# One list of expert blocks in the last network: sent rows carry residual, gate and token number, and the expert stage writes the output

## The diff under test

The three lists become one, with 92 blocks. A row of the list is 260 numbers wide: the normalised row, the residual row with the shared network's result added, the token's number and its gate. The send takes its positions from where they were computed, 108 rows at a time, after the shared network's result is there. The expert stage multiplies by the gate and adds the residual in one instruction, and scatters each block's rows to the output by token number; rows that hold no token carry a number beyond the end, and are dropped. The combining stage is gone. The blanking in `mix0` writes the wider list.

```diff
-        self.blocks = -(-(B * R * k // 128 + experts) // 4) * 4
+        self.blocks = -(-(B * TOK * k // 128 + experts) // 4) * 4
...
         experts(nc, g, d, f, r)
-        after(nc, g, d, f, r)
...
# scatter, SyncE
+                sp.wait_ge(s_clear, V)
                 for i in range(B):
+                    j = i % V
                     wait(sp, s_in, NC * (i - 1))
                     sp.dma_start(xnT[i % U][:], d["xnT"][i]).then_inc(s_xnT[i % U], 16)
                     sp.dma_start(r.w[:, i * share:(i + 1) * share], d["exp" + str(f.layer)][:, i * share:(i + 1) * share]).then_inc(r.s_w, 16)
-                    wait(sp, s_posall, i + 1)
-                    sp.dma_start(pos_out[:, i * R:(i + 1) * R, :].rearrange("t p k -> p t k"), tile_of(r.pos, i), allow_slow_non_contiguous=(K == 1)).then_inc(s_pos_out, 16)
-                    while tiles < NF and (tiles + 1) * 128 <= (i + 1) * R:
-                        j, n = tiles % V, tiles // V
-                        sp.wait_ge(s_pos_out, 16 * (i + 1))
-                        wait(sp, s_freed[j], 16 * TT * K * n)
-                        rows = slice(tiles * 128, tiles * 128 + 128)
-                        sp.dma_start(xr[j][:], d["xf"][:, rows, :].rearrange("t p e -> p t e")).then_inc(s_xr[j], 16)
-                        sp.dma_start(pr[j][:], pos_out[:, rows, :].rearrange("t p k -> p t k"), allow_slow_non_contiguous=(K == 1)).then_inc(s_xr[j], 16)
-                        tiles += 1
+                    wait(sp, s_freed[j], 16 * TT * (i // V))
+                    sp.dma_start(rows[j][:, :, 0:D], d["xf"][:, i * R:(i + 1) * R, :].rearrange("t p e -> p t e")).then_inc(s_xr[j], 16)
# scatter, GpSimd
+                for i in range(B):
+                    j = i % V
+                    pool.wait_ge(s_xr[j], 16 * (i // V + 1))
+                    pool.wait_ge(s_posall, i + 1)
+                    pool.wait_ge(s_h, i + 1)
+                    pool.wait_ge(s_named, 2 * i + 2)
+                    for t in range(TT):
+                        pool.indirect_dma_start(xs, bass.IndirectOffsetOnAxis(ap=r.pos[:, i * TT + t, :], axis=0),
+                                                rows[j][:, t, :], None).then_inc(s_freed[j], 16)
# scatter, VectorE
+                        row = rows[a.i % V]
+                        wait(dve, s_freed[a.i % V], 16 * TT * (a.i // V))
+                        nc.vector.tensor_copy(row[:, :, 2 * D:2 * D + 1], ids[:, a.i * TT:(a.i + 1) * TT].unsqueeze(2)).then_inc(s_named, 1)
+                        nc.vector.tensor_copy(row[:, :, 2 * D + 1:2 * D + 2], tile_of(r.top, a.i)[:, :, 0:1]).then_inc(s_named, 1)
                         wait(dve, s_down, a.i + 1)
-                        nc.vector.tensor_tensor(tile_of(g.h, a.i), psY[0:R, 0:TT * D].rearrange("p (t e) -> p t e", t=TT), tile_of(g.h, a.i),
+                        nc.vector.tensor_tensor(row[:, :, D:2 * D], psY[0:R, 0:TT * D].rearrange("p (t e) -> p t e", t=TT), tile_of(g.h, a.i),
                                                 ALU.add).then_inc(s_h, 1)
# experts
-    U = 4
+    U = 8
...
-            for t in range(TT):
-                turns(eng, U, lag_max, lambda m, j: body(t, t * N, m, j), N)
+            turns(eng, U, lag_max, lambda m, j: body(0, 0, m, j), N)
...
-                        wait(sp, s_xturn, freed(base, a))
-                        sp.dma_start(x[a.j][:], xs[t][bass.ds(a.i * G * 128, G * 128), :].rearrange("(b p) e -> p b e", p=128)
-                                     ).then_inc(s_x[a.j], 16)
+                        wait(sp, s_y, freed(base, a))
+                        sp.dma_start(x[a.j][:], xs[a.i * 128:(a.i + 1) * 128, :]).then_inc(s_x[a.j], 16)
...
-                        nc.vector.tensor_copy(y[a.j][:].rearrange("p b e -> p (b e)"), psY[:, 0:G * D]).then_inc(s_y, 1)
+                        nc.vector.tensor_copy(to[a.j][:], x[a.j][:, 2 * D:2 * D + 1]).then_inc(s_to, 1)
+                        wait(dve, s_down, base + a.i + 1)
+                        nc.vector.scalar_tensor_tensor(y[a.j][:], psY[:, 0:D], x[a.j][:, 2 * D + 1:2 * D + 2], x[a.j][:, D:2 * D],
+                                                       ALU.mult, ALU.add).then_inc(s_y, 1)
...
+                for i in range(N):
+                    j = i % U
+                    pool.wait_ge(s_to, i + 1)
+                    pool.wait_ge(s_y, i + 1)
+                    pool.indirect_dma_start(out, bass.IndirectOffsetOnAxis(ap=to[j][:], axis=0), y[j][:], None,
+                                            bounds_check=NTOK - 1, oob_is_err=False).then_inc(s_y_out[j], 16)
# mix0
-        blank = ph.sb("blank", [128, FFN1.blocks * D])
+        blank = ph.sb("blank", [128, 4, WIDE])
...
-                for xs in d["xs1"]:
-                    act.dma_start(xs.rearrange("(p m) e -> p (m e)", p=128), blank[:]).then_inc(s_blanked, 16)
+                for lo in range(0, FFN1.rows, 512):
+                    act.dma_start(d["xs1"][lo:lo + 512, :].rearrange("(p m) e -> p (m e)", p=128), blank[:].rearrange("p m e -> p (m e)")).then_inc(s_blanked, 16)
```

More of the change, by code:

```diff
@@ L874, in _, with ffn @@
                             shift_of(0, out)
-def ffn(nc, g, d, f, after):
+def ffn(nc, g, d, f):
     with Phase(nc, f"ffn{f.layer}") as own:
@@ L885, in ffn @@
         r.counts = own.sb("counts", [128, TT, f.E])
-        r.expert_row = own.sb("expert_row", [1, TT * f.blocks], I32)
+        r.expert_row = own.sb("expert_row", [1, f.blocks], I32)
         r.w = own.sb("experts", [128, f.E * f.W])
@@ L1111, in lists @@
     with Phase(nc, f"lists{f.layer}") as ph:
-        whole = ph.sb("whole", [128, TT, E], I32)
-        nblk = ph.sb("nblk", [128, TT, E])
-        run = [ph.sb(f"run{n}", [128, TT, pad + E]) for n in range(2)]
+        held = ph.sb("held", [128, E])
+        whole = ph.sb("whole", [128, E], I32)
+        nblk = ph.sb("nblk", [128, E])
+        run = [ph.sb(f"run{n}", [128, pad + E]) for n in range(2)]
         block_no = ph.sb("block_no", [128, chunks])
         below = ph.sb("below", [128, E])
-        owner = ph.sb("owner", [128, TT, chunks])
-        owner_i = ph.sb("owner_i", [128, TT, chunks], I32)
+        owner = ph.sb("owner", [128, chunks])
+        owner_i = ph.sb("owner_i", [128, chunks], I32)
         s_iota, s_step, s_out, s_in = (ph.sem(n) for n in ("iota_set", "step", "table_out", "table_in"))
@@ L1136, in _ @@
                 step(nc.vector.memset(run[1][:], 0.0))
-                step(nc.vector.tensor_scalar(whole[:], r.counts[:], 127.0, None, ALU.add))
+                step(nc.vector.tensor_tensor(held[:], r.counts[:, 0, :], r.counts[:, 1, :], ALU.add))
+                step(nc.vector.tensor_tensor(nblk[:], held[:], r.counts[:, 2, :], ALU.add))
+                step(nc.vector.tensor_scalar(whole[:], nblk[:], 127.0, None, ALU.add))
                 step(nc.vector.tensor_scalar(whole[:], whole[:], 7, None, ALU.logical_shift_right))
@@ L1140, in _ @@
                 step(nc.vector.tensor_scalar(nblk[:], nblk[:], 1.0, None, ALU.max))
-                step(nc.vector.tensor_copy(run[0][:, :, pad:], nblk[:]))
+                step(nc.vector.tensor_copy(run[0][:, pad:], nblk[:]))
                 now, s = 0, 1
                 while s < E:
-                    step(nc.vector.tensor_tensor(run[1 - now][:, :, pad:], run[now][:, :, pad:], run[now][:, :, pad - s:pad + E - s], ALU.add))
+                    step(nc.vector.tensor_tensor(run[1 - now][:, pad:], run[now][:, pad:], run[now][:, pad - s:pad + E - s], ALU.add))
@@ L1146, in _ @@
                     now, s = 1 - now, 2 * s
-                last = run[now][:, :, pad:]
+                last = run[now][:, pad:]
                 step(nc.vector.tensor_tensor(nblk[:], last, nblk[:], ALU.subtract))
-                step(nc.vector.tensor_scalar(r.counts[:], nblk[:], 128.0, None, ALU.mult))
+                step(nc.vector.tensor_scalar(nblk[:], nblk[:], 128.0, None, ALU.mult))
+                step(nc.vector.tensor_tensor(r.counts[:, 2, :], nblk[:], held[:], ALU.add))
+                step(nc.vector.tensor_tensor(r.counts[:, 1, :], nblk[:], r.counts[:, 0, :], ALU.add))
@@ L1151, in _ @@
+                step(nc.vector.tensor_copy(r.counts[:, 0, :], nblk[:]))
                 dve.wait_ge(s_iota, 1)
-                for t in range(TT):
-                    for c in range(chunks):
-                        step(nc.vector.tensor_scalar(below[:], run[now][:, t, pad:], block_no[:, c:c + 1], None, ALU.is_le))
-                        step(nc.vector.tensor_reduce(owner[:, t, c:c + 1], below[:], AX.X, ALU.add))
+                for c in range(chunks):
+                    step(nc.vector.tensor_scalar(below[:], last, block_no[:, c:c + 1], None, ALU.is_le))
+                    step(nc.vector.tensor_reduce(owner[:, c:c + 1], below[:], AX.X, ALU.add))
@@ L1156, in _ @@
                 step(nc.vector.tensor_scalar(owner[:], owner[:], float(E - 1), None, ALU.min))
                 step(nc.vector.tensor_copy(owner_i[:], owner[:]))
+                g.list_steps1 = done[0]
```

(139 more changed lines are left out.)

## What the kernel has to compute

```python
def _L1_ffn_ref(x, gate_w, w1, w2, w3, sw1, sw2):
    E = 8
    K = 1
    D = 128
    I = 512
    xf = x.reshape(-1, D)
    logits = xf @ gate_w.T
    wts, idx = jax.lax.top_k(logits, K)
    wts = jax.nn.softmax(wts, axis=-1)
    comb = jnp.einsum('nke,nk->ne', jax.nn.one_hot(idx, E, dtype=xf.dtype), wts)
    h = jax.nn.silu(jnp.einsum('nd,eid->nei', xf, w1)) * jnp.einsum('nd,eid->nei', xf, w3)
    y = jnp.einsum('nei,edi->nd', h * comb[:, :, None], w2)
    y = y + jax.nn.gelu(xf @ sw1.T, approximate=False) @ sw2.T
    return y.reshape(x.shape)
...
    h = h + _L1_ffn_ref(_layernorm(h, axis=-1), ...)
```

## The kernel as it stood

| what | value |
|---|---|
| time, median of 3 runs | 3423.36 us |
| time of the profiled execution | 3441.58 us |
| span of its profile | 3439.9 us |
| busy: TensorE, VectorE, ScalarE, GpSimd | 2715.0, 2018.0, 1260.4, 1713.0 us |
| first and last load of a normalised image for the shared network (L1219) | 2701.0, 2980.0 us |
| gathers of the last stage (L1530, combine), and the mean of one | 32, 998 ns |
| sends to the lists (L1240), and the mean of one | 81, 959 ns |
| TensorE instructions of the expert stage, 108 blocks (L1407, L1421, L1429, L1439) | 108 + 432 + 432 + 864 |

### Its profile

How to read it: one execution, slowest core, us unless ns; L and a number is a source line. 1 busy time by engine, 2 the same in 40 slices (tenths; PEclk the granted TensorE clock), 3 DMA queues, 4 the chain that set the end, 5 groups by cost and what they waited for, 6 DMA issues and landing times. The chain is left out here.

```text
span 3439.9 us, 59686 instructions
## 1 busy us (share of the span) xinstructions
PE 2715.0 (79%) x16422; PEld 2003.3 (58%) x16422; DVE 2018.0 (59%) x6559; ACT 1260.4 (37%) x2544; POOL 1713.0 (50%) x1951
## 2 busy tenths in 40 slices
PE   6868878888753999999999966667986577599990
PEld 5644545454432888999999852223974355466660
DVE  4766787878761455578868865554558211145551
ACT  1224555555541433444444423223531121122220
POOL 4750577777704764277757777883002122202334
PEclk9987787878876999999999977777985788799995
DMA  6875566776629776566666644332332233311223
GB/s 197 259 204 90 126 150 153 168 171 143 163 81 234 208 212 181 146 180 182 179 169 180 177 147 137 99 99 82 106 90 91 61 80 76 65 41 51 55 57 86
DMA packets 648829, 462.19 MB, mean 134 GB/s; under 512 B 143495, under 2 KB 609105, under 8 KB 647105
## 3 DMA queue, kind: packets, MB, share of 16 engines
q1 hardware_dynamic: 435736, 267.93, 30.5%
q0 software_dynamic: 49696, 95.67, 10.6%
q10 hardware_dynamic: 163080, 94.78, 9.6%
HBM read 245.91 MB, written 212.16 MB: 133 GB/s over the span
## 5 line engine op out<-in xcount | busy, mean ns | idle before, releaser
L2078 POOL DMA_INDIRECT weights_ring<-ys,ffn_pos x448 | 442.2, 987 | 252.9 <-issue 129.9
L595 POOL DMA_INDIRECT xs<-front_rows,front_rpos x448 | 433.8, 968 | 266.3 <-issue 135.8
L796 DVE TENSOR_REDUCE front_negmax<-front_psN 108x1 f32<-108x324 f32 x768 | 328.7, 486 | 152.9 <-PE front_psN L647 148.2
L1847 PE MATMUL exp_psH<-weights_experts,exp_xT 128*128 x1688 | 406.9, 384 | 6.0 <-DVE exp_hid L2014 4.0
L1847 PEld LDWEIGHTS exp_psH<-weights_experts,exp_xT 128*128 128x128 f32 x1688 | 307.8, 192 | 44.8 <-issue 10.2
L722 ACT ACTIVATE front_probs<-front_psS 108x972 f32<-108x972 f32 x256 | 250.9, 980 | 159.3 <-PE front_psS L625 152.9
L2014 DVE TENSOR_TENSOR exp_hid<-exp_hid,exp_psH 128x512 f32<-128x512 f32 x211 | 144.4, 684 | 225.8 <-ACT exp_hid L1899 224.1
L2065 POOL DMA_INDIRECT xs<-weights_ring,ffn_pos x208 | 203.7, 980 | 112.2 <-issue 70.6
L647 PE MATMUL front_psN<-front_k_stack,front_q_stack 96*108 96x324 bf16 x768 | 200.6, 363 | 68.5 <-DVE front_context L835 32.6
L2183 POOL DMA_INDIRECT mix_got<-ys,ffn_pos x208 | 204.5, 983 | 59.2 <-issue 57.0
L1863 PE MATMUL exp_psY<-weights_experts,exp_hidT 128*128 x1688 | 224.8, 276 | 2.4 <-DVE exp_hidT L2019 1.7
(11 more groups left out here) (290 smaller groups left out, 5837.2 us busy)
## 6 DMA issues: line engine op xcount, KB each, us to landing
exp_x<-xs SPq DMA_DIRECT2D x952, 64.0 KB
ys<-exp_y ACTq DMA_DIRECT2D x211, 256.0 KB
emb_patches<-in_patches SPq DMA_DIRECT2D x32, 588.0 KB, 5.9
front_q_stack<-q_scratch SPq DMA_DIRECT2D x192, 81.0 KB
front_k_stack<-k_scratch SPq DMA_DIRECT2D x192, 81.0 KB
weights_experts<-in_exp ACTq DMA_DIRECT2D x8, 1536.0 KB, 8.8
v_scratch<-emb_v SPq DMA_DIRECT2D x32, 324.0 KB
front_v<-v_scratch SPq DMA_DIRECT2D x32, 324.0 KB
```

Source lines behind the costliest of these rows:

```text
L595: pool.indirect_dma_start(d["xs0"][tile.group], bass.IndirectOffsetOnAxis(ap=rpos[j][0:tile.rows, k:k + 1], axis=0), rows[j][0:tile.rows, ...
L796: nc.vector.tensor_reduce(negmax[score % 2][:, t, k:k + 1], psN[0:R, t, 0:TOK], AX.X, ALU.max, negate=True).then_inc(s_max, 1)
L1847: mm = nc.tensor.matmul(psH[a % 2][:, b // 2, (b % 2) * 2 * I:(b % 2 + 1) * 2 * I], xT[a % 2][:, b * 128:(b + 1) * 128], w[:, bass.ds(at[b ...
L2078: pool.indirect_dma_start(got[u % S][0:tile.rows, k, :], None, d["ys0"][t], bass.IndirectOffsetOnAxis(ap=r.pos[0:tile.rows, tile.n, k:k + ...
```

## Timing with the edit

Run time went down by 5.6%.

The changed kernel took 3230.76 us (median of 4 runs, 3225.46 to 3239.57), against 3424.7 us before (median of 4). The ratio is 0.9437, with a 95% interval from 0.9418 to 0.9456. Its profile spans 3231.4 us, 208.5 us less than the profile of before. The medians differ by 193.9 us: the execution of the kernel before that was profiled took 3441.58 us, 17 us more than the median, while the profiled one of the changed kernel took 3233.17.

What follows compares the result with a forecast made beforehand. SyncE's wait for positions was taken to bound sending, and TensorE both the expert stage and sending after the change. Sum: 3423 - 90 - 55 - 72 + 5 = 3211, so about 3210 us, from 3165 to 3260.

Steps and rivals of the forecast that it cites:

- sending: Sending of rows to the lists: an image takes 6.2 us in place of about 9, so 90 us less.
- the experts: Expert blocks: 92 replace 108 at about 3.1 us each and two drains between lists go, about 55 us less.
- the end: Final gathering, about 3362 to 3440 us, gives way to the last scatter's tail, some 5 us: 72 us less.
- what was added: Sent rows twice as wide, blanked list from 7.1 to 12.2 MB, a few small copies: perhaps 5 us more.
- the largest term: The 90 us forecast to be saved while rows are sent to the lists, 32 x 2.8.
- that round trip: While rows are sent, SyncE waits between image loads for positions to land in memory: 169.5 of 220 us.
- The way in which it would have ended slower: Doubled rows make sending slow, an image taking about 13.5 us: near 3435 us in all; chance of slower 0.02.

## Review

### Why the prediction was right, and where it was not

The time forecast was 3210 us, within 3165 to 3260; it came to 3230.76. The main cause of the outcome is the sending stage, which fell from 309.3 to 210.1 us, because SyncE no longer waits for the positions to land in memory and because the positions no longer go there at all. The sum came out partly by luck: sending gave 9 us more than forecast and the experts 3 more, the end gave 8 less, and what was added cost 8 more, so that the terms, 212 us in all, met the 208.5 us between the two profiles. Between the medians lie only 193.9 us: the execution of the kernel before whose profile gave the rows took 3441.58 us, and the forecast subtracts from 3423. That is most of the 21 us by which the time was missed. And the reason given for the largest term was only half of it.

- Sending, forecast 90 us less because SyncE's loads no longer wait for the positions to land in memory: 99.2 us less. An image takes 5.84 us where 6.2 was taken; the granted clock was 1.00, and the first product took 2.60 us in place of 3.87. But "the change drops that round trip" named one cause where there were two. With that wait alone moved two images later in the kernel before, sending fell only to 256.3 us, 53 of the 99. The image loads then landed in 10.9 us in place of the changed kernel's 2.3, later than the 9.0 us by which a load is issued ahead. The other cause is the position traffic, which the forecast put at nothing. With the positions only stored again in the changed kernel, and not waited for until two images later, sending rose from 210.1 to 270.3 us, and with the read back as well to 283.0; with the store waited for at once it took 346.8 us. So the traffic is enough by itself to slow the stage, and the prompt wait costs 77 us on top of it. The wait was not tried without the traffic that it waits for, and that the 46 us left in the kernel before are the traffic's is read from the landing times.
- That traffic could be read in the trace of before: 32907 packets moved 16.78 MB there between 2740 and 2960 us, 18112 of them under 512 B. The Trainium skill, "DMA: Bandwidth & Descriptors", section "Specifications", gives 512 B as the least transfer for line rate, and "Rules for kernel authors" there says that a strided last dimension becomes one descriptor per element. The traces agree: with the store put back alone, 21 stores of 324 positions account for 6804 of the 9486 packets under 512 B, and the core moves 112 GB/s at a DMA share of 0.92, where the changed kernel moves 149 GB/s at 0.52. The small packets take little time themselves, 9 ns each by the median; it is the other packets that take longer, those of the image loads 235 ns on average in place of 74.
- The expert stage, forecast 55 us less for 92 blocks in place of 108 and two drains: 58.2 less. With 108 blocks in the one list it was 50.4 us longer, 3.15 us a block, so TensorE's work per block is the price, full block or empty. The other 7.8 us were not taken apart.
- The end, forecast 72 us less because the final gathering goes and only the tail of the last scatter, some 5 us, replaces it: 63.9 less, from 76.5 to 12.6 us. The gathering is gone as forecast; the tail was mis-sized. The last scatter's issue ends at 3221.25 us, no DMA moves after 3222, and the span ends at 3231.4. The trace of before shows a like gap after GpSimd's last indirect DMA of the sending stage, which ends at 2998.0 us, while the expert stage's first loads go out at 3007.31:

```profile
2997.06 0.96 POOL L1240 DMA_INDIRECT xs<-scat_xrows,scat_prows  x1 [0.30 <-issue]
3007.31 3.30 SPq L1383 DMA_DIRECT2D exp_x<-xs  x6
```

So some 10 us could have been taken from there. What fills the gap was not tried.

- What is added, forecast at 5 us for wider rows, more blanked bytes and small copies: mixing alone took 11.6 us more. The term was too low, and the blanked bytes as such were not its reason: 23 issues in a row hold ScalarE for 29.46 us, where 3 larger ones took 1.81, and with the same writes issued one a turn mixing took 334.1 us, less than the 338.3 before. The doubled rows themselves cost nothing that shows: a send takes 987 ns where it took 959.
- The way in which it would have ended slower, sending slowed by the doubled rows to 13.5 us an image, did not come: the sends of one image are issued within 3.6 us of its 5.84. By the forecast's own terms such an image makes 3445 us (3423 + 32 x 4.5 - 55 - 72 + 5), not 3435.

### What to carry to other kernels

When a wait for a small transfer sets the pace, ask two things: what stands behind the wait, and what the transfer does to the others once nobody waits. Moving the wait late gave 53 of the 99 us of the sending stage here; the rest came only with positions that are not stored at all. And 23 writes issued in a row held the compute engine that issued them for 29.46 us here: spread over its turns, the same writes cost the stage nothing.

### What the runs showed of the hardware that was not expected

- 324 numbers of 4 bytes, stored image by image and not promptly waited for, raised the DMA share from 0.52 to 0.92 while throughput fell from 149 to 112 GB/s. Their own packets took 9 ns each by the median; the packets of the image loads beside them took 235 ns on average in place of 74, at an unchanged median of 56.
- Blanking writes of 520 KB took ScalarE's queue 1.28 us each in a row (29.46 / 23), and about 0.34 us each when spaced.
- Between GpSimd's last indirect DMA and the next stage, or the end, lay 9.3 us in the kernel before and 10.2 in the changed one, with no bytes moving for most of it.
